# Attention block of one image pair: another order of the work at the end of each query block

### What does this kernel compute?

```python
x = _gn(x)                                   # group norm, x is (2, 512, 64, 64)
g_vec  = mean(softmax(xf, axis=2) * xf, axis=2)      # xf: (2, 512, 4096)
kv_in  = concatenate([broadcast(g_vec), xf], axis=1)
q = _proj(_proj(xf, q_w1, ...), q_w2, ...)   # 256 channels; _proj: 1x1 conv, affine, relu
k = _proj(_proj(kv_in, k_w1, ...), k_w2, ...)
v = _proj(kv_in, v_w, ...)
attn = softmax(einsum('bcn,bcm->bnm', q, k) * 256 ** -0.5, axis=-1)
ctx  = einsum('bnm,bcm->bcn', attn, v)
out  = x_in + _proj(ctx, o_w, ...)           # back to 512 channels
```

### What was edited?

In the last step of a block, unless it is the last block of an image, all eight score groups of the next tile come ahead of the context of this one. ScalarE does the four exponentials, q_high and two of the four casts to pt_hi ahead of ctx_part_out; the other two casts lie between the output relus. VectorE takes maximum, turns and row_inverse ahead of finish_context. GpSimd splits three chunks ahead of the first residual, and the stores of the output follow the transfers of the turned tile.

```diff
 # GpSimd, attend, i == TPB - 1
-                        for co in range(NC):
-                            add_residual(g, co)
-                    if not last or i < TPB - 1:
-                        pt_low(g * TPB + i + 1)
+                    if not last:
+                        pt_low(g * TPB + TPB, range(NCH - 1))
...
+                    add_residual(g, 0)
+                    if not last:
+                        pt_low(g * TPB + TPB, range(NCH - 1, NCH))
+                    for co in range(1, NC):
+                        add_residual(g, co)
 # SyncE, attend
-                    turn_tile(t0 + TPB, 0, store_out)
+                    turn_tile(t0 + TPB, 0, lambda c: None)
+                    for co in range(NC):
+                        store_out(co)
 # ScalarE, attend
                     if not last:
+                        for c in range(NCH):
+                            exponential(t + 1, parity, c)
                         q_high(i % 2, g * (TPB // 2) + i // 2 + 1, t * NJ + NJ)
+                        pt_high(t + 1, 0)
+                        pt_high(t + 1, 1)
                     ctx_part_out(t, i % 2)
                     ct_high(t, g * NC, i)
-                    for co in range(NC):
-                        project_out(g, co)
-                        if not last:
-                            exponential(t + 1, parity, co)
...
                     if not last:
-                        for c in range(NCH):
-                            pt_high(t + 1, c)
+                        pt_high(t + 1, 2)
+                    project_out(g, 0)
...
+                    project_out(g, 1)
+                    if not last:
+                        pt_high(t + 1, 3)
+                    project_out(g, 2)
+                    project_out(g, 3)
 # TensorE, attend
-                        for j in range(HELD if own else NJ):
+                        for j in range(NJ):
                             score(t + 1, (i + 1) % 2, j)
...
                     if own:
-                        if more:
-                            score(t + 1, (i + 1) % 2, HELD)
                         turn_context(t, g * NC, i)
-                        if more:
-                            for j in range(HELD + 1, NJ):
-                                score(t + 1, (i + 1) % 2, j)
                         for co in range(NC):
                             project_out(g, co)
 # VectorE, attend
-                        for j in range(HELD if own else NJ):
+                        for j in range(NJ):
                             copy_scores(t + 1, j)
...
                     if more_images:
                         piece_stats(b, blk, i)
                     if not last:
-                        q_low(t + 2, i % 2)
-                        finish_context(t, i % 2)
-                        copy_scores(t + 1, HELD)
-                        ct_low(t, i)
-                        for j in range(HELD + 1, NJ):
-                            copy_scores(t + 1, j)
                         row_max(t + 1, parity)
                         turn(t + 1)
                         row_inverse(t + 1, parity)
+                        q_low(t + 2, i % 2)
+                        finish_context(t, i % 2)
+                        ct_low(t, i)
                         continue
```

More of the change, by code:

```diff
@@ L35 @@
 NJ = HW // BLK
-HELD = 6
 CHUNK = 1024
@@ L284, in kv_weights_low, with pt_low @@
                                         ALU.subtract).then_inc(wkv_split, 1)
-            def pt_low(t):
-                for c in range(NCH):
+            def pt_low(t, chunks):
+                for c in chunks:
                     pool.wait_ge(pt_hi_done, t * NCH + c + 1)
@@ L297, in attend @@
                 for i in range(TPB):
-                    if i == TPB - 1:
-                        if last and more_images:
-                            q_weights_low(b + 1)
-                        for co in range(NC):
-                            add_residual(g, co)
-                    if not last or i < TPB - 1:
-                        pt_low(g * TPB + i + 1)
+                    if i < TPB - 1:
+                        pt_low(g * TPB + i + 1, range(NCH))
+                        continue
+                    if not last:
+                        pt_low(g * TPB + TPB, range(NCH - 1))
+                    elif more_images:
+                        q_weights_low(b + 1)
+                    add_residual(g, 0)
[3 more added lines that the diff above has]
+                        add_residual(g, co)
             def image(b, more_images):
@@ L324, in image @@
                 nc.gpsimd.tensor_tensor(wo_lo[:], x_res[:], wo_hi[:].bitcast(F32), ALU.subtract).then_inc(wo_split, 1)
-                pt_low(b * NT)
+                pt_low(b * NT, range(NCH))
                 with pool.Fori(0, NBLK - 1) as blk:
@@ L641, in attend @@
                     if not last:
+                        for c in range(NCH):
+                            exponential(t + 1, parity, c)
                         q_high(i % 2, g * (TPB // 2) + i // 2 + 1, t * NJ + NJ)
+                        pt_high(t + 1, 0)
+                        pt_high(t + 1, 1)
                     ctx_part_out(t, i % 2)
                     ct_high(t, g * NC, i)
-                    for co in range(NC):
-                        project_out(g, co)
-                        if not last:
-                            exponential(t + 1, parity, co)
-                        if last and more_images and co == 0:
-                            x_high_block(b + 1, 0, x_hi, HALVES)
-                    if not last:
-                        for c in range(NCH):
-                            pt_high(t + 1, c)
+                    if not last:
+                        pt_high(t + 1, 2)
+                    project_out(g, 0)
+                    if last and more_images:
+                        x_high_block(b + 1, 0, x_hi, HALVES)
+                    project_out(g, 1)
[3 more added lines that the diff above has]
+                    project_out(g, 3)
                 if last and more_images:
```

### What does the profiler show before the change?

One profiled execution on the slowest core, in us unless ns is written; L12 is line 12 of the kernel. 1 busy time (PEld: TensorE's weight loads), 2 busy tenths in 40 slices (PEclk: granted clock), 3 DMA queues, 4 the chain that ended last, 5 costly groups with the idle time before them and its releaser, 6 DMA issues.

```text
span 2200.7 us, 31229 instructions
## 1 busy us (share of the span) xinstructions
PE 1963.7 (89%) x9656; PEld 1636.2 (74%) x9656; DVE 1189.7 (54%) x2244; ACT 883.1 (40%) x1282; POOL 889.7 (40%) x516
## 2 busy tenths in 40 slices
PE   0689989898989989898968999989898989898986
PEld 0568878787877878787756787778787878787875
DVE  5986655555454545454549665545454544444451
ACT  0553333434343434343447333443343433434343
POOL 0245433434343434344334552343343434433443
PEclk9999999999999999999979999999999999999998
DMA  6022155657575766666663222656566665657574
GB/s 217 20 77 76 53 167 178 200 172 224 172 228 174 213 193 190 193 197 186 207 219 121 82 91 79 193 169 207 173 197 184 183 183 169 188 165 216 162 217 135
DMA packets 358314, 366.98 MB, mean 167 GB/s; under 512 B 25600, under 2 KB 324864, under 8 KB 358272
## 3 DMA queue, kind: packets, MB, share of 16 engines
q1 hardware_dynamic: 358272, 366.46, 54.9%
HBM read 206.97 MB, written 159.38 MB: 166 GB/s over the span
## 4 chain that ended last, share of the span: by engine, by line
PE 44%; issue 19%; POOL 14%; DMA 8%; DVE 6%; SPq 4%; ACT 3%; POOLq 0%; DVEq 0%; ACTq 0%
PE ps L715 28%; POOL pt_lo L289 12%; PE ps L782 11%; PE ps L783 5%; DMA pt_raw<-probs_scratch 3%; DMA x_res<-in_x_dram 2%; DVE x_blk L907 2%; DMA probs_scratch<-probs 2%; DMA out_dram<-y_out 2%; SPq L406 2%; POOL y_out L247 1%; DVE bn_part L1241 1%; DVE max_part L1235 1%; ACT probs L589 1%; ACT y_out L616 1%
## 5 line engine op out<-in xcount | busy, mean ns | idle before, releaser
L289 POOL TENSOR_TENSOR pt_lo<-pt_raw,pt_hi 128x1024 fp32r<-128x1024 f32 x256 | 612.6, 2393 | 762.5 <-ACT pt_hi L596 762.5
L782 PE MATMUL ps<-v_hl,pt_hi 128*128 128x512 f32 x2048 | 733.7, 401 | 18.4 <-POOL pt_lo L289 18.3
L596 ACT CAST pt_hi<-pt_raw 128x1024 fp32r<-128x1024 f32 x256 | 268.5, 1049 | 786.1 <-DMA pt_raw<-probs_scratch 772.8
L783 PE MATMUL ps<-v_hl,pt_lo 128*128 128x256 f32 x2048 | 577.3, 282 | 0.0
L1016 DVE TENSOR_SCALAR_CACHE_REDUCE probs<-ps 128x512 f32<-128x512 f32 x512 | 346.7, 690 | 314.2 <-PE ps L715 252.3
L715 PE MATMUL ps<-k_hi,q_hi 128*128 128x512 f32 x1024 | 424.3, 414 | 99.8 <-DVE probs L1016 93.1
L1027 DVE STREAM_TRANSPOSE probs<-probs 128x1024 f32<-128x1024 f32 x256 | 318.9, 1246 | 315.8 <-ACT probs L589 300.1
L782 PEld LDWEIGHTS ps<-v_hl,pt_hi 128*128 128x128 f32 x2048 | 387.7, 189 | 118.6 <-issue 12.9
L715 PE MATMUL ps<-k_lo,q_hi 128*128 128x512 f32 x1024 | 412.4, 403 | 0.0
L715 PE MATMUL ps<-k_hi,q_lo 128*128 128x512 f32 x1024 | 411.2, 402 | 0.0
L783 PEld LDWEIGHTS ps<-v_hl,pt_lo 128*128 128x128 f32 x2048 | 389.6, 190 | 2.4
(11 more groups left out here) (126 smaller groups left out, 2146.6 us busy)
## 6 DMA issues: line engine op xcount, KB each, us to landing
probs_scratch<-probs SPq DMA_DIRECT2D x256, 512.0 KB, 3.7
pt_raw<-probs_scratch SPq DMA_DIRECT2D x1024, 128.0 KB, 2.8
x_res<-in_x_dram SPq DMA_DIRECT2D x96, 256.0 KB, 3.3
x_img<-in_x_dram SPq DMA_DIRECT2D x16, 1024.0 KB, 10.7
out_dram<-y_out SPq DMA_DIRECT2D x64, 256.0 KB, 4.6
x_blk<-in_x_dram SPq DMA_DIRECT2D x28, 512.0 KB, 3.7
q_scratch<-lin SPq DMA_DIRECT2D x32, 256.0 KB, 2.0
q_raw<-q_scratch SPq DMA_DIRECT2D x64, 128.0 KB, 2.8
```

The costliest lines, as they stand in the source:

```text
L289: nc.gpsimd.tensor_tensor(pt_lo[:, c].rearrange("p m (a j) -> p m a j", a=NQ), pt_raw[:, c % 2].rearrange("p a m j -> p m a j"), pt_hi[:, ...
L596: nc.scalar.copy(pt_hi[:, c].rearrange("p m (a j) -> p m a j", a=NQ), pt_raw[:, c % 2].rearrange("p a m j -> p m a j")).then_inc(pt_hi_don ...
L782: nc.tensor.matmul(bank, pt_hi[:, c, k], v_hl[:, m], start=(m == 0), stop=False)
L783: last = nc.tensor.matmul(bank[:, 0:TC], pt_lo[:, c, k], v_hl[:, m, 0:TC], start=False, stop=(m == NT - 1))
```

### How long did it take before?

| what | value |
|---|---|
| median of three runs | 2203.85 us (2202.83 to 2204.41) |
| profiled execution, its own time | 2202.49 us |
| span of the profile | 2200.7 us |
| TensorE matmul (PE) busy | 1963.7 us, 89% |
| VectorE (DVE) busy | 1189.7 us, 54% |
| ScalarE (ACT) busy | 883.1 us, 40% |
| GpSimd (POOL) busy | 889.7 us, 40% |
| mean granted TensorE clock | 0.964 |

### What was predicted before the run?

TensorE was taken to bound the attention, with the loss at block ends. Removed waits of 6.54 us against new ones of 6.35 and 8.15 summed to +10 us: 2214 us, 8 in 10 between 2190 and 2240.

### Did it help?

Change in run time: +0.52%.

The changed kernel takes 2213.97 us (median of five runs, 2212.22 to 2215.60) against 2203.48 us in runs beside them: a ratio of 1.0052, 95% interval 1.0037 to 1.0066. It is 10.5 us slower. The forecast was 2214.

The account below looks back on a forecast made before the run.

Parts of the forecast that it names:

- The old wait goes: At fourteen block ends, the next tile's score matmuls no longer wait for VectorE, a wait of 6.54 us at the end shown.
- A new one of the same size comes: At block ends TensorE's transposes wait for ctx_part behind ScalarE's second cast: 6.35 us idle, 8.15 in image 0.
- The sum of +10 us: Over the fourteen block ends, new waits less old: 7 x (6.35 - 6.54) + 7 x (8.15 - 6.54).
- ScalarE catches up at the longer block end: At block ends the next tile's exponentials may start 1.7 us sooner, held only by the maximum.
- Piece statistics ahead of the maximum: At image 0's block ends VectorE takes these first and their data lands late: about 1.8 us more.
- The clock's fall remains: At block ends TensorE's clock still falls after a long gap, now on the projections; no separate size given.
- The way it could have been faster: Second cast's transfer lands without ScalarE's 2.13 us wait, shrinking all fourteen gaps: 2184 us; chance of any faster result 0.25.

### Why was the prediction right?

The main cause of the outcome is the place of two casts in ScalarE's queue. At a block end the change puts ScalarE's casts of the next tile's first two chunks ahead of ctx_part_out, and the second of them waits for a transfer that lands 3 to 5 us after the context has ended, at the first block end of an image 6 to 8 us. TensorE's transposes of the context, and the projections behind them, need ctx_part, so TensorE waits too. With ctx_part_out and ct_high put ahead of all the casts, and the casts among the output relus, the kernel took 2140.2 us, 3% less than the kernel before. With one cast left ahead it took 2184.0. The changed kernel, with two, takes 2214.

- **The old wait goes.** Forecast: with all eight score groups ahead of the context, the 6.54 us wait of the score matmuls at each of fourteen block ends disappears. It did: TensorE's waits for VectorE's copies of the scores fell from 93.1 to 7.1 us, and what is left is not at a block end. The size was taken from one end: the mean of the fourteen is 6.14 us, so the forecast had 5.6 us too much in all for what goes.
- **A new one of the same size comes.** Forecast: 6.35 us per block end in image 1 and 8.15 in image 0 (the first of the two images, whose block ends also take statistics of pieces of the next image): the second cast's lateness plus the way through ctx_part, transposes and ct_low. Measured: 5.80 + 0.92 = 6.72 and 7.39 + 0.92 = 8.31.
- **The sum of +10 us was met in part by luck.** By the trace the block ends cost 7 x 8.31 + 7 x 6.72 - 86.0 = some 19 us more, nearly twice the forecast. Two waits elsewhere fell by some 8 us, which the forecast did not have (for pt_lo from 18.3 to 14.0, for x_lo_odd from 9.2 to 5.3), and the runs came to 10.5. Why these two fell no run shows.
- **ScalarE catches up at the longer block end,** so that the exponentials wait only for the maximum. True at thirteen of the fourteen block ends, where they start within 0.5 us of its end. At the first one of image 1 they trail it by 1.4 us (1452.89, 1454.25), right behind the preceding cast, and TensorE waits 8.16 us. The other six of image 1 wait 5.41 us on the mean, with the 0.92 6.33, so the 0.4 us that image 1's figure was short are that one end.
- **Piece statistics ahead of the maximum cost image 0 another 1.8 us.** The size was right (8.31 against 6.72, 1.6 us). But the forecast named one limit where there are two. With the maximum alone put ahead of the statistics the kernel took 2213.6 us (ratio 1.0030 to the kernel before, where it was 1.0052), and image 0's wait for the context fell only from 7.4 to 7.1 us, because two residual loads then ran just ahead of the turned chunks and delayed the casts by 1.2 us on the mean, most of the 1.5 us that the earlier maximum had won. Only with both moved did it come to 2200.4, and image 0's wait to 5.7 us.
- **The clock's fall remains, now on the projections.** Granted clock 0.50 (1.2 GHz) from 508 to 513 us in the kernel before, on the scores; 0.50 from 503 to 507 us after, on the projections; 1.00 (2.4 GHz) soon behind both. At this block end, before, fifteen matmuls took 6.25 us from the end of the gap; after, eleven took 4.86 us: at 0.23 us each at full pace, some 2.8 and 2.3 us lost.
- **The way it could have been faster,** the second cast's transfer landing without a wait, did not occur: ScalarE waited 2.57 us for it at the block end at 494 us, ahead of the cast that began at 499.19.

The Trainium skill, Perfetto Trace Analysis, section "Tensor Engine Instruction (MATMUL, LD_WEIGHTS)", says that ScalarE, VectorE and GpSimd take their instructions strictly first in, first out. The trace agrees: ctx_part, whose inputs were ready 6 us earlier, started at 500.14 behind a cast that began at 499.19.

### What carries over to other kernels?

When work of the next tile is pulled ahead of the end of this one, look at each engine's queue for an operation of this tile that the bottleneck needs, and ask what the operations now ahead of it wait for: an engine at 40% busy can hold TensorE for 6 us by waiting in order for a transfer. Count the removed wait and the new one separately, and over all their occurrences and not from one row: here 86 us went and 105 came, and the one row had the removed wait 0.4 us too long at each of fourteen places. And where moving one blocker changes nothing, look whether the time has passed to a second one right behind it before calling the first harmless.

### What the hardware did that was not expected

With ctx_part_out put ahead of all the casts, TensorE stood still for 1.1 to 2.7 us at a block end, ran two transposes, and stood still for another 0.92 us. At seven of the fourteen ends the clock fell all the same: behind the one at 488 us the granted clock was 0.58 on the mean from 489.3 to 493.0 us and 1.00 from 494, and projections started 0.43 us apart in between. At the other seven it stayed at 1.00, as behind the one at 589 us. The length of the stops does not tell the two kinds apart: in image 1 every one of the seven ends has the same stops, 1.08 and 0.92 us, and the clock fell at three of them and stayed at four. What decides it no run here shows. In the changed kernel, with stops of 5.1 to 9.5 us, it fell at all fourteen; TensorE's busy time is 1966.1 us there and 1947.7 with the short stops.

The residual loads, 512 KB, delayed a following chain of transfers when issued 1.0 us ahead of it: on the mean of seven block ends 11.18 us passed from exponentials to first cast. Issued 2.5 us ahead they cost little (10.11 us), and issued behind the chain it took 9.95 us.
